# Three of seven one-hot blocks of the gather keys made by VectorE instead of ScalarE

### What is the reference?

```python
def _L0_gnn_ref(x, edge_index, edge_attr, W1, b1, W2, b2):
    src, dst = edge_index[0], edge_index[1]
    msg = jax.nn.relu(x[src] + edge_attr)
    agg = jax.ops.segment_sum(msg, dst, num_segments=x.shape[0])
    h = x + agg
    h = jax.nn.relu(h @ W1 + b1)
    return h @ W2 + b2
h = jnp.maximum(_layernorm(x, axis=-1), 0.0)
x = x + _L0_gnn_ref(h, edge_index, edge_attr_64, L0_gnn_W1, L0_gnn_b1, L0_gnn_W2, L0_gnn_b2)
```

### Which lines change?

ScalarE makes blocks 0 to 3 of each chunk's one-hots as before (four Abs passes, one Relu pass over 2048 columns). VectorE makes blocks 4 to 6, one `tensor_scalar` each (equal to the row number, times 1/2048), f16 from SBUF to SBUF, at the beginning of its chunk, before the accumulates and picks. The semaphore `dve_hots` counts these; TensorE waits for it beside `act_hots`, and so does the load that refills the keys. The compares of chunk 0, which VectorE makes for all seven blocks, are unchanged.

```diff
--- before.py
+++ after.py
@@ -83,6 +83,7 @@
 ROWS_AT = 11
 ROWS_A_LOAD = 4
 KEY_BLOCKS = N_GROUPS
+ACT_BLOCKS = 4
 KEYS_BEHIND = 1
 POOL_LOW = 3
 WARM_ROWS = (P, P - 1, P // 2)
@@ -322,6 +323,7 @@
         key_bias_made = sem("key_bias_made")
         key_distances = sem("key_distances")
         act_hots = sem("act_hots")
+        dve_hots = sem("dve_hots")
         scattered = sem("scattered")
         accumulated = sem("accumulated")
 
@@ -484,6 +486,7 @@
                 if (t, h) == (1, 0):
                     sp.wait_ge(keyhot_ready, 1)
                 sp.wait_ge(act_hots, t * SLOTS + (end - SLOTS))
+                sp.wait_ge(dve_hots, t * SLOTS + (end - SLOTS))
                 sp.dma_start(key_pair[h][:, :, :].rearrange("p c e -> p (c e)"),
                              key_table[rows].rearrange("c e -> (c e)").partition_broadcast(P)
                              ).then_inc(key_loaded[h], 16)
@@ -705,7 +708,7 @@
                 if u >= 2 or not first(t):
 
                     act.wait_ge(cands_ready, pe_before(*back(t, u, 1)) + CANDS_FREE)
-                for a in range(KEY_BLOCKS):
+                for a in range(ACT_BLOCKS):
                     last = nc.scalar.activation(keyhot[u % 2][:, a, 0:n], key[u][:, P * PE_MAX - n:], ACT.Abs,
                                                 bias=key_bias[:, a:a + 1])
                 last.then_inc(key_distances, 1)
@@ -713,7 +716,7 @@
             def key_hots(t, u):
                 n = pe_tiles(t, u) * P
                 act.wait_ge(key_distances, t * SLOTS + u)
-                nc.scalar.activation(keyhot[u % 2][:, :, 0:n], keyhot[u % 2][:, :, 0:n], ACT.Relu,
+                nc.scalar.activation(keyhot[u % 2][:, 0:ACT_BLOCKS, 0:n], keyhot[u % 2][:, 0:ACT_BLOCKS, 0:n], ACT.Relu,
                                      bias=hot_bias[:, 0:1], scale=-1.0 / SCALE).then_inc(act_hots, 1)
 
             def compare_keys(t, u):
@@ -809,6 +812,7 @@
                     last = nc.vector.tensor_scalar(keyhot[0][:, a, :], key[0], key_iota[:, a:a + 1], 1.0 / SCALE,
                                                    ALU.is_equal, ALU.mult)
                 last.then_inc(keyhot_ready, 1)
+                dve.sem_inc(dve_hots, 1)
 
             for g in range(N_GROUPS):
                 dve.wait_ge(x_loaded[g], 16)
@@ -908,6 +912,20 @@
                                                scalar=float(LAST_NODES + MARGIN), in1=outside_1[:, :],
                                                op0=ALU.is_lt, op1=ALU.max).then_inc(outside_ready, 1)
 
+            def compare_keys(t, u):
+
+                n = pe_tiles(t, u) * P
+                if u % PAIR == 0 or first(t):
+                    dve.wait_ge(key_loaded[u // PAIR], t * 16 + 16)
+
+                if u >= 2 or not first(t):
+
+                    dve.wait_ge(cands_ready, pe_before(*back(t, u, 1)) + CANDS_FREE)
+                for a in range(ACT_BLOCKS, KEY_BLOCKS):
+                    last = nc.vector.tensor_scalar(keyhot[u % 2][:, a, 0:n], key[u][:, P * PE_MAX - n:],
+                                                   key_iota[:, a:a + 1], 1.0 / SCALE, ALU.is_equal, ALU.mult)
+                last.then_inc(dve_hots, 1)
+
             def begin_picks(t, u):
 
                 if u > 0 or not first(t):
@@ -1043,12 +1061,14 @@
 
                 if u == 0:
                     candidate_masks(t)
+                compare_keys(t, u)
                 if u % 2:
                     for n in late:
                         accumulate(*back(t, u, n), scattered_through=n - late[-1], behind=True)
                 if since >= 1:
                     combine(*back(t, u, 1), between, back(t, u, 2) if since >= 2 else None)
 
+            compare_keys(0, 1)
             dve.wait_ge(meta_loaded, 16 * 3)
             candidate_numbers()
             candidate_masks(0)
@@ -1203,6 +1223,7 @@
 
                 c = t * SLOTS + u
                 pe.wait_ge(act_hots, c + 1)
+                pe.wait_ge(dve_hots, c + 1)
                 for i in range(pe_tiles(t, u)):
                     bank = ps_cand[cand_bank(t, u, i)]
                     uses = bank_uses_before(t, u, i)
```

### What does the profiler show before the change?

One profiled execution on the slowest core, in us unless ns is written; L12 is line 12 of the kernel. 1 busy time (PEld: TensorE's weight loads), 2 busy tenths in 40 slices (PEclk: granted clock), 3 DMA queues, 4 the chain that ended last, 5 costly groups with the idle time before them and its releaser, 6 DMA issues.

```text
span 1430.3 us, 22853 instructions
## 1 busy us (share of the span) xinstructions
PE 1393.5 (97%) x7713; PEld 712.2 (50%) x7713; DVE 1221.8 (85%) x1877; ACT 1085.9 (76%) x1180; POOL 1075.8 (75%) x1134
## 2 busy tenths in 40 slices
PE   4989999999999999999999999999999999999997
PEld 2544555555555555555555555555555555454453
DVE  7788988888888888888888888888888888888887
ACT  6986877787777777777877778777777777777772
POOL 7777777777777777777777777777777777777775
PEclk9999999999999999999999999999999999999999
DMA  7223223233232332332323323233232332323221
GB/s 235 58 56 91 74 77 92 62 92 84 68 91 64 89 86 65 93 83 71 93 58 93 84 69 92 59 93 86 68 92 59 92 77 77 86 64 93 63 83 28
DMA packets 62958, 115.86 MB, mean 81 GB/s; under 512 B 22924, under 2 KB 28832, under 8 KB 62840
## 3 DMA queue, kind: packets, MB, share of 16 engines
q1 hardware_dynamic: 26040, 75.73, 16.6%
q0 software_dynamic: 35792, 36.60, 13.1%
q10 hardware_dynamic: 1008, 2.06, 0.4%
HBM read 110.96 MB, written 3.34 MB: 80 GB/s over the span
## 4 chain that ended last, share of the span: by engine, by line
PE 76%; POOL 11%; DVE 4%; issue 4%; ACT 3%; DMA 1%; DVEq 0%; ACTq 0%; POOLq 0%
PE ps_cand L1214 72%; POOL gath L363 11%; ACT keyhot L709 1%; PE ps L392 1%; PE ps_cand L1193 1%; ACT keyhot L716 1%; DVE parts L978 1%; DMA gath<-h_table,idx_all 1%; PE ps L424 1%; DVE gath L930 1%; PE ps L417 1%; DVE picked L923 1%; DMA xh<-x_rows 0%; ACT agg L680 0%; DVE ends L988 0%
## 5 line engine op out<-in xcount | busy, mean ns | idle before, releaser
L363 POOL DMA_INDIRECT gath<-h_table,idx_all x1112 | 1059.0, 952 | 339.2 <-issue 324.2
L1214 PE MATMUL ps_cand<-table_hi,keyhot 128*128 128x448 f16 x3444 | 1217.5, 354 | 10.0 <-ACT keyhot L716 7.2
L1214 PE MATMUL ps_cand<-table_lo,keyhot 128*128 128x448 f16 x3444 | 1216.7, 353 | 0.0
L709 ACT ACTIVATE keyhot<-key_pair,key_bias 128x512 f16<-128x512 f16 x861 | 539.8, 708 | 91.0 <-PE ps_cand L1214 90.9
L1214 PEld LDWEIGHTS ps_cand<-table_hi,keyhot 128*128 128x128 f16 x3444 | 337.4, 98 | 337.9 <-issue 19.4
L1214 PEld LDWEIGHTS ps_cand<-table_lo,keyhot 128*128 128x128 f16 x3444 | 337.7, 98 | 307.3 <-issue 2.9
L716 ACT ACTIVATE keyhot<-keyhot,hot_bias 128x3584 f16<-128x3584 f16 x123 | 403.7, 3282 | 4.0
L923 DVE TENSOR_TENSOR picked<-ps_cand,cand_mask 128x448 f32<-128x448 f32 x496 | 305.9, 617 | 71.5 <-PE ps_cand L1214 67.2
L930 DVE TENSOR_REDUCE gath<-picked 128x64 f32<-128x448 f32 x496 | 303.6, 612 | 4.4
L978 DVE SCALAR_TENSOR_TENSOR parts<-ps_edge,side 128x832 f32<-128x832 f32 x242 | 235.3, 1014 | 0.0
L988 DVE TENSOR_REDUCE ends<-parts 128x128 f32<-128x1664 f32 x122 | 228.7, 1875 | 0.0
(11 more groups left out here) (90 smaller groups left out, 185.7 us busy)
## 6 DMA issues: line engine op xcount, KB each, us to landing
edge_pair<-edges_t SPq DMA_DIRECT2D x62, 832.0 KB
gath<-h_table,idx_all POOLq DMA_INDIRECT x1112, 2.4
key_pair<-key_table SPq DMA_DIRECT2D x61, 256.0 KB
gath<-h_table SPq DMA_DIRECT2D x512, 0.2 KB
h_table<-xh SPq DMA_DIRECT2D x7, 224.0 KB, 2.8
part_x<-x_t SPq DMA_DIRECT2D x29, 48.0 KB
out<-part_out SPq DMA_DIRECT2D x29, 48.0 KB
xh<-x_rows ACTq DMA_DIRECT2D x4, 224.0 KB, 5.2
```

The source lines that it names most:

```text
L363: nc.gpsimd.indirect_dma_start(out=rows[:, r, :], out_offset=None, in_=h_table, in_offset=bass.IndirectOffsetOnAxis(ap=idx[:, r:r + 1], ax ...
L709: last = nc.scalar.activation(keyhot[u % 2][:, a, 0:n], key[u][:, P * PE_MAX - n:], ACT.Abs, bias=key_bias[:, a:a + 1])
L1214: last = nc.tensor.matmul(bank[:, 0:D * CAND], keyhot[u % 2][:, a, i * P:(i + 1) * P], half[:, a, :, :].rearrange("p d b -> p (d b)"), sta ...
```

### How fast was the old version?

| | |
|---|---|
| time, median of 3 | 1430.99 us (1430.97 to 1431.11) |
| the profiled execution, its time | 1432.47 us |
| its span in the profile | 1430.3 us |
| TensorE (PE) busy | 1393.5 us, 97% |
| VectorE (DVE) busy | 1221.8 us, 85% |
| ScalarE (ACT) busy | 1085.9 us, 76% |
| GpSimd (POOL) busy | 1075.8 us, 75% |
| chain that ended last | PE 76%, POOL 11%, DVE 4%, issue 4%, ACT 3%, DMA 1% |

### Did it help?

New time over old: 1.0041, so close to no change.

The change makes the kernel a little slower: 1436.38 us (median of 8 runs, 1435.51 to 1440.72) against 1431.05 us for the kernel before beside it (8 runs, 1430.14 to 1431.99). The ratio is 1.0041, with a 95% interval of 1.003 to 1.0052. The forecast was 1485 us.

What follows compares the result with a forecast made beforehand. TensorE and GpSimd were taken to set the pace, with longer gathers going straight into the end. 1431 us plus 55 for disturbed gathers minus 1 gave 1485 us, range 1442 to 1530, slower at 0.84.

Steps and rivals of the forecast that it cites:

- What sets the pace: GpSimd's 1112 gathers at 1.25 us make 1390 of the 1430.3 us span; a longer gather goes straight into the end.
- The mechanism: VectorE's three added compares a chunk disturb GpSimd's gathers; this was expected to decide, costing 55 us.
- the rival that the prediction named: VectorE alone waits for the port, gathers stay at 1.25 us, ScalarE's relief shows: 1428 us; faster given 0.07.
- The size: Gathers lose 0.23 us per compare, 0.7 us for three, taken as 0.45 us a chunk: 55 us.
- The gain from ScalarE: ScalarE sheds 3.5 us a chunk; TensorE waited 7.2 us for its pass, mostly at the start: worth 0 to 5 us.

Runs made afterwards that it cites:

- 3 x 117 shape: Kernel before plus three spare VectorE compares a chunk, source three rows of 117 columns, result one row of 351: 1430.65 us against 1430.98.

### Why was the prediction wrong?

**The main cause of the outcome.** The kernel became 5.3 us slower (1431.05 to 1436.38 us) because some of VectorE's new f16 compares hold up an indirect gather on GpSimd, which sets the pace. In the steady part of the trace after (the 1004 gathers from 163 us on), 53 gathers take 0.97 us or more and lose 6.9 us over 0.945 us; before it was 13 with 1.6 us. That is 5.3 us more. (That this equals the difference of the medians is partly chance; see what stays open.) Three such compares a chunk added to the kernel before, with ScalarE unchanged and nobody waiting for them, made it 1440.99 us against 1433.03. Reductions in their place (341 ns each, the compares 371) gave 1433.48. The same compare, of 351 columns in a shape that keeps it out of the two-port modes explained below, gave 1430.65 against 1430.98.

**What sets the pace: right, with less behind it than said.** The prediction said that a longer gather goes straight into the end. The last gather starts at 1422.05 us after and at 1419.89 us before, which is 2.16 us of the 2.6 us between the spans. But with one gather a chunk fewer the kernel before takes 1424.66 us: TensorE's chain is only 6 us behind GpSimd's.

**The mechanism: right.** VectorE's compares disturb the gathers, and neither ScalarE's lighter load (with it alone 1433.18 against 1433.03 us) nor VectorE's fuller one is felt. The first table splits the long gathers of each trace by what VectorE runs beside them. "Other" has neither the window one-hot (`onehot`) nor the candidate mask (`cand_mask`) beside it, two operations that read two f32 operands from SBUF and that stand beside the long gathers of the kernel before too:

| kernel | beside one-hot or mask: number, us lost | other: number, us lost |
|---|---|---|
| before | 13, 1.6 | 0 |
| ScalarE relieved, no compares | 18, 2.2 | 0 |
| reductions added | 21, 2.7 | 0 |
| compares in one-port shape added | 22, 2.5 | 0 |
| compares added | 25, 5.4 | 30, 3.0 |
| after | 21, 4.2 | 32, 2.7 |

Only with the compares of 512 columns is there anything in the second column, and only with them does the loss in the first rise above 2.7 us.

The second table sorts the gathers that overlap a group of three compares by when the group starts. Each entry is the number of gathers and, of them, the long ones:

| the group starts | after | compares added | compares in one-port shape added |
|---|---|---|---|
| over 0.4 us before the gather | 40, 0 | 35, 0 | 42, 0 |
| up to 0.4 us before the gather | 55, 33 | 55, 33 | 48, 0 |
| after the gather's start | 62, 20 | 61, 22 | 72, 21 |

With the fast compares, the groups of the first row end within the gather's first 0.4 us, and no gather beside them is long; those of the second row reach further into it, and 33 of 55 gathers are long. In the same place the other shape has none of 48. The 21 in the last column all run beside the window one-hot.

The hold-up goes both ways. In the steady part of the kernel after, 69 of the 336 compares take over 371 ns where the median is 346, up to 553, and VectorE loses 9.7 us by them, more than the 5.3 us that the gathers lose by them; with the compares added to the kernel before it is 65 and 9.1 us. In the one-port shape all 336 take 380 to 396 ns. VectorE had time to wait and GpSimd had not. So the rival that the prediction named, that VectorE alone waits, is true of the larger part of the hold-up but not of all.

The Trainium skill, SBUF — State Buffer, Who interferes with whom, says that a VectorE operation in a two-port mode (one in which it uses the pair of ports it shares with GpSimd beside its own) and a GpSimd instruction exclude each other from that pair for the whole instruction, and that reductions never take it. The Trainium skill, VectorE: DVE Perf Modes, What auto-detection actually checks, says which shapes enter those modes. The runs with reductions and with the 3 x 117 shape agree, and so does the hold-up in both directions. "For the whole instruction" does not hold for these gathers: of 134 compares that start within the first 0.5 us of a gather in the kernel after, none takes over 350 ns, and 104 of the 157 gathers that overlap a compare are not long. That the lock itself is the cause no counter here shows; it fits all six kernels.

**The size: the step that failed.** The prediction took 0.23 us of lost gather time for each compare from one place at start-up, where 1.63 us were lost beside seven, cut the resulting 0.7 us a chunk to 0.45 and multiplied by 123. The steady part lost 5.3 us for its 336 compares, 0.016 us each, or 0.05 us a chunk: a tenth of the 0.45. The start-up rows stand unchanged in the kernel after:

```profile
18.84 3.53 DVE L812 TENSOR_SCALAR keyhot<-key_pair,key_iota 128x512 f16<-128x512 f16 x7 [0.46 <-ACT key_pair L670]
18.91 2.56 POOL L588 DMA_INDIRECT warm<-x_rows,iota_p  x1 [0.31 <-issue]
21.77 0.93 POOL L588 DMA_INDIRECT warm<-x_rows,iota_p  x1 [0.30 <-issue]
```

There seven compares follow one another through a whole gather. In the loop there are three within 0.9 to 1.1 us, and two thirds of the gathers that they overlap (104 of 157) are not long at all: whether one is depends on when the compares start, as the second table shows. A long one loses 0.13 us on average and 0.4 at most, against 1.6 at start-up. Taking one event and multiplying by a count took "overlaps" for "collides". The trace before had a warning: the f32 `tensor_scalar` of L803 at 28.79 us runs beside a gather of 0.94 us, and that one was not weighed.

```profile
28.79 0.48 DVE L803 TENSOR_SCALAR x_sq<-x_sq 128x496 f32<-128x496 f32 x1
...
28.82 0.94 POOL L363 DMA_INDIRECT gath<-h_table,idx_all  x1 [0.30 <-issue]
```

**The gain from ScalarE: bounded right, then spent.** The prediction allowed 0 to 5 us for the start-up wait of TensorE that a shorter ScalarE pass removes, and put 1 into its sum. TensorE's wait for the one-hots fell from 7.2 to 1.6 us. The waits of TensorE for VectorE's picks grew in its place; the kernel before, then after:

```profile
PE ps_cand L1214 <- DVE picked L923: 2.7, 1, 2.7
```

```profile
PE ps_cand L1235 <- DVE picked L941: 9.8, 3, 8.7
...
PE ps_cand L1235 <- ACT keyhot L719: 1.6, 1, 1.6
```

The 8.7 us are one wait that ends at 125.02 us, where VectorE is behind with its work of the start; before, TensorE went on there at 125.13 us, after the wait of 2.7 us. Arriving earlier, it only stood longer, and then ran at a lower granted clock. The stretch from 125 to 131 us, before and then after (the granted clock is the third number from the right, 0.72 and 0.50 of full speed: 0.50 is the level of 1.2 GHz, 0.72 a mean over both levels):

```profile
125.00:131.00 6.00, 5.87 (x23) 2.66 (x24) 6.00 (x8) 2.14 (x4) 4.59 (x5) 0.72 0.16 27
```

```profile
125.00:131.00 6.00, 5.98 (x17) 2.44 (x18) 6.00 (x8) 2.24 (x4) 4.52 (x5) 0.50 0.14 27
```

From then on TensorE is 1.1 us later than before (its matmuls start at 703.15 instead of 702.04 us in the steady part). Whether this costs anything at the end was not tried by itself. In the pair with one gather a chunk fewer, where the medians differ by 1.0 us, the two traces differ by 0.4 us in span and the matmuls by 0.4 us.

**What stays open.** The traces differ by 2.6 us and the medians by 5.3. The trace accounts for its own difference: the steady part starts 0.85 us earlier, the long gathers lose 5.3 us more, and the undisturbed gathers come every 1.2485 us where before they came every 1.2508, which gives back 2.3 us. So the last gather starts 2.2 us later. No trace shows an execution of the median length. The traces with added compares, in either shape, have the quicker step, and so has the kernel before with fewer gathers; those with reductions and with ScalarE relieved alone have the slower one. What sets it is not known; if it differs from one execution to the next of one kernel, its 2.3 us could cover the 1.6 us by which the median of the kernel after lies above its profiled execution, but that was not seen. With the compares added to the kernel before, the median lies 4.2 us above the profiled execution, which is more than that. Nor is it shown which gathers were long in the other runs of the kernel after, which spread over 5.2 us (the kernel before over 1.9).

### What carries over to other kernels?

When one engine gathers without a pause, work put on another engine is free only if it doesn't hold up a gather: here as much VectorE time in reductions cost nothing, and f16 compares in their fast mode 5 to 8 us. Moving work off an engine that nobody waits for brings nothing, here 0.1 us. A collision seen once at a dense place tells neither how often it happens nor how much it costs in the loop: look in the steady part for operations of the same kind that overlap, and count in how many of them, and by how much, the other engine was in fact held up.

### What did the runs show of the hardware that was not expected?

- Whether an indirect gather of 0.94 us is held up by a fast f16 compare depends on when the compares start. Of 55 gathers that started up to 0.4 us after a group of three, 33 were long; of 40 where the group had started earlier than that, none. The 53 long ones lost 0.13 us on average.
- The hold-up is mutual: a compare of 346 ns took up to 553 ns beside a gather, and one that started in the first 0.5 us of a gather none over 350 ns (134 of them).
- The compare of 351 columns in the one-port shape took 390 ns, the fast one of 512 columns 371 ns, or 346 ns undisturbed. What the fast mode saves at the same width was not measured.
- Operations of VectorE on two inputs from SBUF also go with longer gathers: in the kernel before all 13 long ones of the steady part stand beside the window one-hot, 9 of them beside the candidate mask as well, and lose up to 0.23 us. Before the steady part it is more, as beside this `tensor_tensor` of the same trace. That they cause it was not tried.

```profile
91.73 1.67 DVE L873 TENSOR_TENSOR side<-dst_i 128x1456 f32<-128x1456 int32 x1
91.81 2.41 POOL L363 DMA_INDIRECT gath<-h_table,idx_all  x1 [0.31 <-issue]
94.52 0.95 POOL L363 DMA_INDIRECT gath<-h_table,idx_all  x1 [0.30 <-issue]
```
